# The attention loop over pairs of head groups written out for all four groups

### What does this kernel compute?

```python
q, k, v = split(x @ W_attn + b_attn)          # 16 heads of 16
att = q @ k.T / sqrt(16) + (alibi + causal) * slope
att = softmax(att)
y = (att @ v) @ W_proj + b_proj
x = layernorm(x + y)
h = silu(x @ w1.T * w1_s) * (x @ w2.T * w2_s)
h = gelu(h @ h1.T * h1_s)
h = gelu(h @ h2.T * h2_s)
x = layernorm(x + h @ w3.T * w3_s)
```

### Which lines change?

The loop over pairs is gone: steps, ring entries and all waits are written out once for the four groups, with each wait on a constant. `plan` gets the number of groups and lays one ring over all 576 steps, without a filler entry at the end of a pair. The loads of q, v and k of the next group follow the same conditions as before. The 22 feed-forward weight chunks that pass through `w_stage` are taken at the first 22 blocks with index 2 or higher in their group, instead of 11 in each pair. The waits in `score_tile`, `weigh`, `take_sums`, `reduce_entry`, `send_max` and `see_chunk` change in the same way as that of `ring_entry`.

```diff
-def plan(NT, SUB):
+def plan(NT, SUB, G):
...
-    steps = [(p, tb, s) for p in range(2) for tb in range(NT) for s in range(SUB * (tb + 1))]
+    steps = [(g, tb, s) for g in range(G) for tb in range(NT) for s in range(SUB * (tb + 1))]
...
-    for p in range(2):
+    for g in range(G):
...
-    due = [(4 * (first_step[k] - LEAD), ring.index(("turn", k)) + 1) for k in range(2 * NT)]
+    due = [(4 * (first_step[k] - LEAD), ring.index(("turn", k)) + 1) for k in range(G * NT)]
...
-    if len(ring) % 2:
-        ring.append(("none", 0))
-        ring_at[-1] = range(ring_at[-1].start, len(ring))
     assert ring_at[-1].stop == len(ring)
     return steps, first_step, chunks, ring, ring_at
...
-    steps, first_step, chunks, ring, ring_at = plan(NT, SUB)
-    NSTEP, NTILE, NRING, NTB = len(steps), 4 * len(steps), len(ring), 2 * NT
+    steps, first_step, chunks, ring, ring_at = plan(NT, SUB, G)
+    NSTEP, NRING, NTB = len(steps), len(ring), G * NT
     SLOTS = 3
     PSLOTS = 12
     LAG = 2
-    assert NTILE % SLOTS == 0 and NTILE % PSLOTS == 0 and NRING % 2 == 0 and ROWS <= P
+    assert ROWS <= P
...
-        CHUNKS = dram["ffn_w"].shape[0] // (G // 2)
+        CHUNKS = dram["ffn_w"].shape[0]
         quiet = [k for k in range(NTB) if k % NT >= 2][:CHUNKS]
-        assert len(quiet) == CHUNKS and CHUNKS * (G // 2) == dram["ffn_w"].shape[0]
+        assert len(quiet) == CHUNKS
...
-            def next_q(i, p, g):
-
+            for g in range(1, G):
                 for c in range(NT):
-                    sp.wait_ge(scores_ready, NTILE * i + 4 * first_step[NT * p + c + 1])
+                    sp.wait_ge(scores_ready, 4 * first_step[NT * (g - 1) + c + 1])
                     load_q(sp, g, c)
-
-            def next_v(i, p, g):
-
                 for c in range(NT):
-                    n = first_step[NT * p + NT - 1] + SUB * (c + 1)
-                    sp.wait_ge(pv_done, NSTEP * i + n + PSLOTS // 4)
+                    sp.wait_ge(pv_done, first_step[NT * g - 1] + SUB * (c + 1) + PSLOTS // 4)
                     load_v(sp, g, c)
-
-            with sp.Fori(0, G // 2 - 1) as i:
-                next_q(i, 0, 2 * i + 1)
-                next_v(i, 0, 2 * i + 1)
-                for c in range(NT):
-                    load_k(sp, 2 * i + 2, 0, c)
-                next_q(i, 1, 2 * i + 2)
-                next_v(i, 1, 2 * i + 2)
-                for c in range(NT):
-                    load_k(sp, 2 * i + 3, 1, c)
-            next_q(G // 2 - 1, 0, G - 1)
-            next_v(G // 2 - 1, 0, G - 1)
+                if g + 1 < G:
+                    for c in range(NT):
+                        load_k(sp, g + 1, (g + 1) % 2, c)
...
-            def ring_entry(i, r):
+            def ring_entry(r):
 
                 kind, what = ring[r]
-                pe.wait_ge(ring_free, NRING * i + r + 1)
+                pe.wait_ge(ring_free, r + 1)
                 if kind == "turn":
-                    pe.wait_ge(neg_ready, NTB * i + what + 1)
+                    pe.wait_ge(neg_ready, what + 1)
...
-                if kind == "none":
-                    nc.tensor.matmul(max_psum[:, r % 2, 0:P], ident[:], ident[:], start=True, stop=True
-                                     ).then_inc(ring_ready, 1)
-                    return
-                p, tb, u, first, heads, c, blocks, _ = what
+                g, tb, u, first, heads, c, blocks, _ = what
                 if (u, first, c) == (0, 0, 0):
-                    pe.wait_ge(q_loaded[tb], Q_DMAS * DMA * (2 * i + p + 1))
-                    pe.wait_ge(k_loaded[p][tb], K_DMAS * DMA * (i + 1))
+                    pe.wait_ge(q_loaded[tb], Q_DMAS * DMA * (g + 1))
+                    pe.wait_ge(k_loaded[g % 2][tb], K_DMAS * DMA * (g // 2 + 1))
...
-            with pe.Fori(0, G // 2) as i:
-                for n in range(NSTEP):
-                    p, tb, s = steps[n]
-                    for j in range(4):
-                        if s == 0 and j == 0:
-                            if n == 0:
-                                for r in ring_at[0]:
-                                    ring_entry(i, r)
-
-                            k = NT * p + tb
-                            pe.wait_ge(max_loaded[k % 4], 2 * DMA * (NTB // 4 * i + k // 4 + 1))
-                        score_tile(i, n, j)
-                        if j == 1 and n >= LAG:
-                            weigh(i, n - LAG)
-                        if n or j:
-                            for r in ring_at[4 * n + j]:
-                                ring_entry(i, r)
-                for n in range(NSTEP - LAG, NSTEP):
-                    weigh(i, n)
+            for r in ring_at[0]:
+                ring_entry(r)
+            for n in range(NSTEP):
+                g, tb, s = steps[n]
+                for j in range(4):
+                    if s == 0 and j == 0:
+                        k = NT * g + tb
+                        pe.wait_ge(max_loaded[k % 4], 2 * DMA * (k // 4 + 1))
+                    score_tile(n, j)
+                    if j == 1 and n >= LAG:
+                        weigh(n - LAG)
+                    if n or j:
+                        for r in ring_at[4 * n + j]:
+                            ring_entry(r)
+            for n in range(NSTEP - LAG, NSTEP):
+                weigh(n)
...
-            with act.Fori(0, G // 2) as i:
-                for n in range(NSTEP):
-                    p, tb, s = steps[n]
-                    skip = max(0, s - SUB * tb) * P
-                    act.wait_ge(pv_done, NSTEP * i + n + 1)
-                    for j in range(4):
-                        e = 4 * n + j
-                        act.wait_ge(scores_ready, NTILE * i + e + 1)
-                        nc.scalar.activation(probs[:, e % PSLOTS, 0:TB - skip], score_psum[:, e % SLOTS, 0:TB - skip],
-                                             ACT.Exp).then_inc(exp_done, 1)
-                        if s == LAG - 1 and n >= LAG and j == 2:
-                            take_sums(i, NT * p + tb - 1)
-                take_sums(i, NTB - 1)
+                act.wait_ge(acc_copied, k + 2)
+                act.dma_start(y_dst[k // NT, k % NT], acc[:, k % 2]).then_inc(y_stored[k % 2], DMA)
+
+            for n in range(NSTEP):
+                g, tb, s = steps[n]
+                skip = max(0, s - SUB * tb) * P
+                act.wait_ge(pv_done, n + 1)
+                for j in range(4):
+                    e = 4 * n + j
+                    act.wait_ge(scores_ready, e + 1)
+                    nc.scalar.activation(probs[:, e % PSLOTS, 0:TB - skip], score_psum[:, e % SLOTS, 0:TB - skip],
+                                         ACT.Exp).then_inc(exp_done, 1)
+                    if s == LAG - 1 and n >= LAG and j == 2:
+                        take_sums(NT * g + tb - 1)
+            take_sums(NTB - 1)
...
-            with dve.Fori(0, G // 2) as i:
-                for n in range(NSTEP):
-                    p, tb, s = steps[n]
-                    for j in range(4):
-                        for r in ring_at[4 * n + j]:
-                            reduce_entry(i, r)
-                    if s == 6 and NT * p + tb in quiet:
-                        see_chunk(i, quiet.index(NT * p + tb))
+            for n in range(NSTEP):
+                g, tb, s = steps[n]
+                for j in range(4):
+                    for r in ring_at[4 * n + j]:
+                        reduce_entry(r)
+                if s == 6 and NT * g + tb in quiet:
+                    see_chunk(quiet.index(NT * g + tb))
...
-            with pool.Fori(0, G // 2) as i:
-                for k in range(NTB):
-                    send_max(i, k)
-                    if k in quiet:
-                        see_chunk(i, quiet.index(k))
+            for k in range(NTB):
+                send_max(k)
+                if k in quiet:
+                    see_chunk(quiet.index(k))
```

More of the change, by code:

```diff
@@ L234, in plan @@
                         last = (c, u, j + heads) == (chunks[tb] - 1, SUB - 1, 4)
-                        ring.append(("unit", (p, tb, u, j, heads, c, blocks, last)))
-            late.append((len(ring) + 3, NT * p + tb))
+                        ring.append(("unit", (g, tb, u, j, heads, c, blocks, last)))
+            late.append((len(ring) + 3, NT * g + tb))
     ring.append(("turn", late.pop(0)[1]))
@@ L393, in _ @@
                          ).then_inc(shared.early_loaded, DMA)
-            sp.wait_ge(y_stored[0], DMA * (NT * (G // 2 - 1) + NT // 2 + 1) + 1)
+            sp.wait_ge(y_stored[0], DMA * (NT * (G - 1) // 2 + 1) + 1)
             load_rows(sp, dram, shared, 0)
@@ L427, in ring_entry @@
                         mm = nc.tensor.matmul(max_psum[:, r % 2, at:at + w], q_block,
-                                              Ks[0:QK_ROWS, p, (8 * c + b) // SUB, first + h, 0:w],
+                                              Ks[0:QK_ROWS, g % 2, (8 * c + b) // SUB, first + h, 0:w],
                                               start=True, stop=not diag)
```

(47 more changed lines are left out.)

### Where does the old version spend its time?

The page is one execution under the profiler, slowest core; times in us unless marked ns, Lnnn a source line. Parts: engine busy times, 40 slices in busy tenths (PEclk is TensorE's granted clock), DMA queues, the critical chain, the costliest instruction groups (busy, mean ns, idle before and its releaser), DMA issues. The chain is left out here.

```text
span 2579.7 us, 43324 instructions
## 1 busy us (share of the span) xinstructions
PE 2444.1 (95%) x13794; PEld 1173.9 (46%) x13794; DVE 1705.2 (66%) x1975; ACT 1480.8 (57%) x2820; POOL 88.8 (3%) x145
## 2 busy tenths in 40 slices
PE   8799999999999988999999999999799999999998
PEld 4333333333333313333333333332288888888886
DVE  6688888877887606888887787884154355435542
ACT  4246666676777683666667677777544333433342
POOL 0000000000000000000000000000000000000000
PEclk9789999999999997999999999999899999999999
DMA  8760001004100003100100201020220000000000
GB/s 250 224 158 28 28 28 28 28 18 122 47 28 28 3 10 104 55 28 28 28 1 28 78 26 38 5 87 5 107 86 8 25 33 30 11 24 33 8 8 9
DMA packets 98007, 123.93 MB, mean 48 GB/s; under 512 B 12704, under 2 KB 75552, under 8 KB 97824
## 3 DMA queue, kind: packets, MB, share of 16 engines
q1 hardware_dynamic: 83680, 85.64, 11.8%
q0 software_dynamic: 9536, 27.53, 3.2%
q10 hardware_dynamic: 4608, 8.39, 0.9%
HBM read 76.17 MB, written 45.09 MB: 47 GB/s over the span
## 5 line engine op out<-in xcount | busy, mean ns | idle before, releaser
L534 DVE TENSOR_REDUCE chunk_max<-max_psum 128x1 f32<-128x1024 f32 (+5 forms) x1120 | 1247.5, 1158 | 368.0 <-PE max_psum L431 193.3
L508 ACT ACTIVATE probs<-score_psum 128x512 f32<-128x512 f32 (+3 forms) x2304 | 1150.9, 564 | 589.4 <-PE score_psum L443 326.1
L427 PE MATMUL max_psum<-Ks,Qs 100*128 100x512 bf16 (+3 forms) x2304 | 673.0, 373 | 57.3 <-DVE chunk_max L534 34.0
L443 PE MATMUL score_psum<-Qs,Ks 102*128 102x512 bf16 (+3 forms) x2304 | 704.1, 365 | 17.2 <-ACT probs L508 15.6
L459 PE MATMUL y_psum<-probs,Vs 128*32 128x512 f32 (+3 forms) x4608 | 576.1, 572 | 7.1 <-DMA Vs<-v_ones_dram 5.7
L427 PEld LDWEIGHTS max_psum<-Ks,Qs 100*128 100x128 bf16 x2304 | 180.1, 99 | 523.2 <-DVE chunk_max L534 259.6
L443 PEld LDWEIGHTS score_psum<-Qs,Ks 102*128 102x128 bf16 x2304 | 216.4, 98 | 431.8 <-ACT probs L508 263.4
L819 PE MATMUL hid_psum<-hid_hi,w_late 128*128 128x512 f32 x1024 | 406.5, 397 | 0.0
L819 PE MATMUL hid_psum<-hid_lo,w_late 128*128 128x512 f32 x1024 | 404.5, 395 | 0.0
L967 DVE TENSOR_TENSOR hid_lo<-full_f,hid_hi 128x512 fp32r<-128x512 f32 x192 | 134.9, 702 | 270.9 <-ACT hid_hi L887 269.9
L885 ACT ACTIVATE full_f<-hid_psum,scales 128x512 f32<-128x512 f32 x128 | 88.2, 689 | 311.6 <-PE hid_psum L819 287.1
(11 more groups left out here) (68 smaller groups left out, 1124.9 us busy)
## 6 DMA issues: line engine op xcount, KB each, us to landing
parts_dram<-parts SPq DMA_DIRECT2D x32, 384.0 KB, 4.3
Qs<-parts_dram SPq DMA_DIRECT2D x192, 64.0 KB
Ks<-parts_dram SPq DMA_DIRECT2D x192, 64.0 KB, 3.3
w_stage<-ffn_w_dram POOLq DMA_DIRECT2D x22, 512.0 KB, 3.8
ffn_w_copy_dram<-w_stage POOLq DMA_DIRECT2D x22, 512.0 KB, 3.4
v_ones_dram<-v_ones SPq DMA_DIRECT2D x32, 256.0 KB, 4.8
Vs<-v_ones_dram SPq DMA_DIRECT2D x32, 256.0 KB, 5.1
yT_dram<-acc ACTq DMA_DIRECT2D x32, 256.0 KB, 2.1
```

Source lines behind the costliest of these rows:

```text
L427: mm = nc.tensor.matmul(max_psum[:, r % 2, at:at + w], q_block, Ks[0:QK_ROWS, p, (8 * c + b) // SUB, first + h, 0:w], start=True, stop=not ...
L443: mm = nc.tensor.matmul(out, Ks[0:ROWS, p, s // SUB, j, (s % SUB) * P:(s % SUB + 1) * P], Qs[0:ROWS, tb, j, skip:TB], start=True, stop=not ...
L508: nc.scalar.activation(probs[:, e % PSLOTS, 0:TB - skip], score_psum[:, e % SLOTS, 0:TB - skip], ACT.Exp).then_inc(exp_done, 1)
L534: nc.vector.reduce_max(chunk_max[:, tb, first:first + heads, u, c], max_psum[:, r % 2].rearrange("p (h k) -> p h k", h=heads)[:, :, 0:bloc ...
```

### What were the times without the change?

| what | before |
|---|---|
| time, median of 3 | 2580.0 us (2577.97 to 2580.73) |
| span of the profiled execution | 2579.7 us |
| its instructions | 43324 |
| PE busy | 2444.1 us (95%) |
| DVE busy | 1705.2 us (66%) |
| ACT busy | 1480.8 us (57%) |
| first and last start of the sending of maxima (L585, 64 times) | 122.1 and 1765.8 us |

### What was expected?

TensorE was taken to bound the attention stage. From 2580 us, 51 us for the border between groups 1 and 2 and 5 us for constant waits were subtracted, giving 2524 us, range 2500 to 2540 us.

### Did it help?

Faster: a run takes 2.3% less time than it did.

The changed kernel takes 2520.8 us (median of 4 runs, 2516.6 to 2523.5) against 2580.4 us before (median of 4, 2578.0 to 2582.4): a ratio of 0.9768, 95% interval 0.9755 to 0.9782, or 59.6 us less.

What follows compares the result with a forecast made beforehand.

Steps and rivals of the forecast that it cites:

- The border like the one inside a pass: Attention, groups 1 to 2: the change makes this border like that between groups 0 and 1, saving 49 to 54 us.
- The hole: Start of the second pass: 23 us with three ScalarE instructions, while the first block's maxima, turn and send run alone.
- the dense rate of maxima: Second pass: maxima run at a start's denser rate, VectorE busy 308.5 of 357 us, 64 ScalarE instructions per 50 us, not 76.
- TensorE bounds the stage: Attention stage: TensorE sets the time, being busy 397.4 of 407 us in a steady stretch.
- The waits on constants: Attention: constant waits drop arithmetic on the loop's register ahead of the waits, estimated at 5 us more saved.
- The stages after: Stages following attention: claimed to stay as they are, with no gain or loss.
- The way to a slower kernel: Attention's second half: doubled code fetched late, 0.25 us for each of 288 steps, 72 us, ending about 2596 us; slower 0.04.

### Why was the prediction right?

The main cause of the 59.6 us is the one plan of the maxima across the border between groups 1 and 2. With constant waits alone, each pair still planned by itself, the kernel took 2568.9 us; with the one plan 2520.8 us, 48.1 us less. Writing out alone gave 11.6 us. (One weight chunk that moved from group 3 to group 1 comes with the one plan and was not tried by itself.)

- The border like the one inside a pass, 49 to 54 us: right in mechanism and size. The stretch from one last block to the next was taken as 461 us across the loop's border and 407 us inside a pass. The traces, cut at the first exponentials, have 461.4 us before and 406.2 us after at the same place; inside the former pass they have 408.8 before and 406.2 after. So the two borders are alike in the changed kernel, as forecast. Of the 55.2 us, 5.3 are there with constant waits alone.
- The hole (the 23 us at the border in which the next pass starts with maxima alone) and the dense rate of maxima after it as the two parts: right in kind, with no sizes given to each. With only the 16 ring entries (units and a turn) that stood ahead of group 2's first score tile laid into group 1, the time fell by 14.4 us (15.8 us of the stretch). The larger part, 33.7 us, separates that kernel from the changed one, and it has two pieces. Some 10 us are a second gap that the prediction didn't see: the maxima of the second block are due right behind those of the first, and between two weighings 12.6 us pass, with VectorE busy 11.3 of them, where an ordinary step takes 2.8. The other 24 us come from moving units out of the dense steps of group 2 into the last block of group 1, which had none. A step with three ring entries took 3.69 us on average and one with two 2.77; in the block without units two of them added 0.43 us to a step of 2.40. With reductions of half the columns in both kernels the whole part shrank from 34.1 to 14.8 us of the stretch. So 19 us of it were TensorE waiting for VectorE. Of the 15 that are left, 6 are the second gap; that the other 9 are units which now run where TensorE waited for exponentials fits the traces (72.9 us busy of 78.2 in the block without units) but was not isolated. The prediction named the dense rate, but the idle time in the last block it had only as the chain of that block, not as room for units.
- TensorE bounds the stage: right as an average, busy 397 of 407 us in a steady stretch. But this did not mean that VectorE costs nothing there: with reductions of half the columns the stretch across the former border, a steady one in the changed kernel, fell from 406.2 to 397.8 us.
- The waits on constants, 5 us more: undersized. Written out with constant waits and the old plan, the kernel took 11.6 us less. By the trace 3.5 us of it lie ahead of the last block of group 1, 5.3 in the stretch across the border, 2.5 in the rest of attention and 1.1 after it (12.4 us between the profiled executions). The piece at the border fits TensorE's stop of 4.3 us between the two passes of the loop, which the prediction had counted with the hole and which the written-out kernel doesn't have. What was left for the waits, about 7 us, is close to the 5 that it gave them.
- The stages after: not forecast to change. They took 732.2 us before, 731.1 us with constant waits alone and 728.8 us after. In the 22.5 us behind the last exponential the granted clock averages 0.71 before and 0.78 after, and the first 16 matmuls of the output projection take 5.38 and 3.69 us. The plan doesn't reach this stage. Over the six kernels traced, with the same code in it, it took 728.8 to 732.2 us in no order that follows the change, so these 3.4 us are not shown to be its effect.
- The way to a slower kernel, code of twice the length fetched late: it didn't occur. The second half of attention runs as fast as the first: group 2's last block to group 3's takes 407.0 us, group 0's to group 1's 406.2 us. The instruction queues moved 1.84 MB against 2.36 MB before.

The sum came to 2524 us against 2520.8 measured. The border's term of 51 us fits to some microseconds (48.1 with the one plan and 4.3 for the stop); the term of the waits was too small.

### What carries over to other kernels?

If a loop's passes are planned one by one, the start and the end of a pass are paid at each border: compare the stretch across the loop's border with the same stretch inside a pass, as here 461 against 407 us. The difference is what a plan over the border can give, and it can be read before anything is built. Look beyond the visible hole: here 14 of the plan's 48 us were the stand ahead of the first score tile and some 10 a second one behind it. The rest was background work that the restart crowded into steps in which TensorE had to wait for VectorE, while the last steps of the pass before had time to spare and no such work.

### What did the runs show of the hardware?

- A busy share near full did not mean that TensorE alone set the pace. It was busy 98% of the stretch across the former border in the changed kernel, and shorter reductions on VectorE still gave 8.5 us of 406. The waits of the changed kernel in group 2, up to its last block, show where the engines meet (who waited for whom, total us, times, longest; L406 computes the units and L506 reduces them, L422 computes the score tiles and L483 takes their exponentials):
```profile
PEld score_psum L422 <- ACT probs L483: 45.9, 99, 0.8
...
PEld max_psum L406 <- issue: 36.0, 50, 0.8
PEld max_psum L406 <- DVE chunk_max L506: 26.6, 38, 1.1
```
  Here the weight loads' 26.6 us of waiting for VectorE told more than the busy share of TensorE's matmuls.
- VectorE's reduction of f32 out of PSUM took 1.22 us for 1024 columns and 0.69 us for 512, so about one nanosecond for each further column. The Trainium skill, "VectorE: DVE Perf Modes", section "The perf-mode tier table", has `tensor_reduce` at the base rate whatever the operand. No run here reduces any other operand, so the traces show the one case and don't test that statement.
- TensorE's granted clock fell to its lower level at the border even in the kernel with constant waits and each pair planned by itself, where TensorE has no stop of 4.3 us: from 980 to 1000 us it averages 0.54 with TensorE busy 17.8 of 20 us, but with few matmuls (63) that wait for VectorE between them. A mean of 0.54 is nearly all the lower level, 1.2 GHz. With the 16 ring entries at the border spread over ten steps the mean is 1.00 from 960 to 980 us and 0.91 from 980 to 1000 us, where the next block's units come in a cluster. What the lower clock cost at the border was not separated from the waits for maxima.
